# The attention layers' normalisation applied on ScalarE instead of VectorE

### What is the reference?

```python
def _layernorm(x, axis=-1, eps=1e-05):
    m = jnp.mean(x, axis=axis, keepdims=True)
    v = jnp.var(x, axis=axis, keepdims=True)
    return (x - m) / jnp.sqrt(v + eps)

x = _layernorm(x + _L0_gnn_ref(x, adj, ...))       # 12-head attention masked by adj, no output projection
x = _layernorm(x + _L1_gnn_ref(x, adj, ...))       # 12-head attention, adj as bias, o @ Wo.T + bo
x = _layernorm(x + _L2_gnn_ref(x, adj, ...))       # two graph-convolution sub-layers, no heads
x = _layernorm(x + _L3_gnn_ref(x, adj, adj, ...))  # as L1, bias adj + adj
```

### What was edited?

In the attention layers the last step of the normalisation, (y - mean) * rstd, moves from two VectorE instructions for each graph to two ScalarE instructions computing rstd*y + (-mean*rstd). They stand at step 7 of ScalarE's program, behind the step's `L_pT` eviction and ahead of its `L_oT` eviction. GpSimd gets two more small instructions at step 4: -mean, and its product with rstd. VectorE gets one more wait, before its first statistics of a graph, for the shift of the graph before. Layer L2 keeps the old form.

```diff
--- before.py
+++ after.py
@@ -116,6 +116,7 @@
     def __init__(self, sb, name):
         self.stats, self.mv = sb(name + "stats", [P, QT, 6]), sb(name + "mv", [P, QT, 2])
         self.var, self.rstd = sb(name + "var", [P, QT]), sb(name + "rstd", [P, QT])
+        self.shift = sb(name + "shift", [P, QT])
 
 
 class Layer:
@@ -395,7 +396,7 @@
                 fold_half.per = fold_done.per = H if L.proj else 0
                 edge_ready.per = rstd_ready.per = 1
                 edge_step.per = 2 if L.n == 0 else 0
-                var_ready.per = 1
+                var_ready.per = 3
                 pt_act.per, pt_dve.per = (H, 0) if L.proj else (H // 2, H // 2)
             else:
                 x_full.per, proj_hi.per, proj_free.per = KC, KC, KC
@@ -634,8 +635,21 @@
 
                 wait_apart(pool, ln_step, ln_step.at(g, measured))
                 g_.tensor_scalar(norm.var[:], norm.mv[:, :, 1], 1.0, eps, ALU.mult, ALU.add).then_inc(var_ready.h, 1)
+                if L.attn:
+                    shift(L, norm, g)
+                    return
                 pool.wait_ge(var_ready.h, var_ready.at(g, first + 1))
                 g_.tensor_tensor(norm.rstd[:], norm.var[:], root[:], ALU.pow).then_inc(rstd_ready.h, 1 + more)
+
+            def shift(L, norm, g):
+
+                pool.wait_ge(var_ready.h, var_ready.at(g, 1))
+                wait_apart(pool, y_ready, y_ready.at(g, 0))
+                g_.tensor_scalar(norm.shift[:], norm.mv[:, :, 0], -1.0, 1.0, ALU.mult, ALU.mult
+                                 ).then_inc(var_ready.h, 1)
+                g_.tensor_tensor(norm.rstd[:], norm.var[:], root[:], ALU.pow).then_inc(var_ready.h, 1)
+                pool.wait_ge(var_ready.h, var_ready.at(g, 3))
+                g_.tensor_tensor(norm.shift[:], norm.shift[:], norm.rstd[:], ALU.mult).then_inc(rstd_ready.h, 1)
 
             def half(L, i, b, prev, cur, nxt):
                 for s in range(H):
@@ -1010,6 +1024,14 @@
                             act.wait_ge(ptp_full.h, ptp_full.at(graph(i, n), h + 1))
                             a_.activation(L.pT[:, (H * (n % GP) + h) % NPT, :, :].rearrange("p k n -> p (k n)"),
                                           pt_ps[h % 2][:], ACT.Copy).then_inc(pt_act.h, 1)
+                        if is_graph(i, b - 2) and s == APPLY:
+                            norm = L.norms[0]
+                            wait_apart(act, rstd_ready, rstd_ready.at(graph(i, b - 2), 1))
+                            for q in range(QT):
+                                tile = L.y[:, QT * (b % GP) + q, :]
+                                ins = a_.activation(tile, tile, ACT.Identity, scale=norm.rstd[:, q:q + 1],
+                                                    bias=norm.shift[:, q:q + 1])
+                            ins.then_inc(y_ready.h, 1)
                         at = head_at(i, b, s, LAG_PV, prev, cur)
                         if at and at[1] % J == J - 1:
                             n, gr = at[0], at[1] // J
@@ -1204,6 +1226,8 @@
                             q = s - 1 - SUM
                             if L.proj:
                                 dve.wait_ge(att_free.h, att_free.at(gpp, 2 * QT + q + 1))
+                            if q == 0:
+                                dve.wait_ge(rstd_ready.h, rstd_ready.at(gpp, 0))
                             ending.statistics_of(q, L.y[:, QT * ppb + q, :])
                         if is_graph(i, b - 2) and SUM <= s < SUM + QT:
                             q = s - SUM
@@ -1222,9 +1246,6 @@
                                             wait=False)
                         if is_graph(i, b - 2) and s == SUM + QT:
                             assert ending.n == L.steps
-                        if is_graph(i, b - 2) and s == APPLY:
-                            wait_apart(dve, rstd_ready, rstd_ready.at(gpp, 1))
-                            apply(ppb)
                         if prev and s == NAT:
                             hs = slice(H * pb, H * pb + H)
```

### What did one profiled run look like?

One profiled execution on the slowest core, in us unless ns is written; L12 is line 12 of the kernel. 1 busy time (PEld: TensorE's weight loads), 2 busy tenths in 40 slices (PEclk: granted clock), 3 DMA queues, 4 the chain that ended last, 5 costly groups with the idle time before them and its releaser, 6 DMA issues. The chain is left out here.

```text
span 3869.8 us, 101279 instructions
## 1 busy us (share of the span) xinstructions
PE 3591.7 (93%) x27136; PEld 3210.7 (83%) x27136; DVE 2930.6 (76%) x10264; ACT 2454.0 (63%) x7832; POOL 1910.6 (49%) x2700
## 2 busy tenths in 40 slices
PE   7999999987999999997899999999996999999998
PEld 6888888876888888886789988888985888888887
DVE  5777777775767767777588888888885777777776
ACT  5777877876877877877233333233324888878786
POOL 2222222224666666665355555555553666666665
PEclk9999999998999999999899999999997999999999
DMA  5555555545454454453201111111103454545453
GB/s 146 125 130 134 130 124 140 132 106 138 116 126 114 117 123 115 117 126 98 70 29 33 33 33 33 33 33 33 33 22 82 111 133 108 135 110 133 113 129 89
DMA packets 193871, 375.44 MB, mean 97 GB/s; under 512 B 25520, under 2 KB 132272, under 8 KB 193712
## 3 DMA queue, kind: packets, MB, share of 16 engines
q1 hardware_dynamic: 193712, 373.79, 39.7%
HBM read 96.87 MB, written 50.33 MB: 38 GB/s over the span
## 5 line engine op out<-in xcount | busy, mean ns | idle before, releaser
L1185 DVE CUSTOM_DVE_ANT_0 L_shifted<-scores,L_edge 128x256 f32<-128x256 f32 x2304 | 876.7, 421 | 689.7 <-PE scores L762 564.7
L996 ACT ACTIVATE L_probs<-L_shifted,L_negmax 128x256 f32<-128x256 f32 x2304 | 1144.3, 501 | 103.4 <-DVE L_negmax L1185 95.7
L648 POOL TENSOR_TENSOR L_fold<-L_shifted 128x256 f32<-128x256 f32 x768 | 573.2, 746 | 564.0 <-DVE L_negmax L1185 525.1
L711 PE MATMUL proj<-L_xT,L_w_hi 128*128 128x256 f32 x3456 | 719.5, 305 | 111.4 <-DVE L_xT L1141 106.7
L711 PEld LDWEIGHTS proj<-L_xT,L_w_hi 128*128 128x128 f32 x3456 | 562.9, 201 | 178.6 <-DVE L_xT L1141 130.2
L785 PE MATMUL probsT<-ident,L_probs 128*128 128x128 f32 x4608 | 698.0, 274 | 5.5 <-ACT L_pT L1011 3.1
L711 PE MATMUL proj<-L_w_hi,L_xT 128*128 128x384 f32 x2304 | 657.4, 348 | 0.0
L679 POOL TENSOR_TENSOR L_hp<-L_hp,L_rows 128x384 f32<-128x384 f32 x384 | 416.8, 1091 | 458.6 <-ACT L_hp L1047 458.0
L1011 ACT ACTIVATE L_pT<-probsT 128x512 f32<-128x512 f32 x960 | 559.4, 583 | 4.2 <-PE probsT L785 3.9
L785 PEld LDWEIGHTS probsT<-ident,L_probs 128*128 128x128 f32 x4608 | 537.4, 141 | 8.1 <-issue 5.2
L762 PE MATMUL scores<-L_kq_stack 96*128 96x256 f32 x2304 | 512.3, 304 | 10.8 <-DMA L_kq_stack<-L_kq_parts 7.9
(11 more groups left out here) (108 smaller groups left out, 6404.6 us busy)
## 6 DMA issues: line engine op xcount, KB each, us to landing
L_kq_stack<-L_kq_parts SPq DMA_DIRECT2D x1152, 192.0 KB, 4.0
x_after<-y SPq DMA_DIRECT2D x96, 384.0 KB, 4.2
x_tiles<-x_after SPq DMA_DIRECT2D x96, 384.0 KB, 3.2
adj_tiles<-adj SPq DMA_DIRECT2D x128, 256.0 KB, 3.3
x_tiles<-x SPq DMA_DIRECT2D x32, 384.0 KB, 3.3
out<-y SPq DMA_DIRECT2D x32, 384.0 KB, 4.2
stage<-L_gnn_Wk SPq DMA_DIRECT2D x3, 576.0 KB, 7.9
stage<-L_gnn_Wq SPq DMA_DIRECT2D x3, 576.0 KB, 7.5
```

The costliest lines, as they stand in the source:

```text
L648: g_.tensor_tensor(L.fold[:], L.shifted[:, h % NSH, :, 0:N // 2], L.shifted[:, h % NSH, :, N // 2:N], ALU.add).then_inc(fold_half.h, 1)
L711: mm = t_.matmul(ps, lhsT(a, c), rhs(b, c), start=n == 0, stop=n == len(terms) - 1)
L996: ins = a_.activation(L.probs[:, s % NPB, q, :], L.shifted[:, s % NSH, q, :], ACT.Exp, scale=-1.0, bias=L.negmax[:, H * b + s, q:q + 1], a ...
L1185: ins = v_.tensor_tensor_reduce(L.shifted[:, h % NSH, q, :], sc_ps[h % 2][:, N * q:N * q + N], L.edge[:, QT * (n % GP) + q, :], 1.0, FMAX, ...
```

### How long did it take before?

| what | value |
|---|---|
| time, median of 3 runs | 3869.3 us (3868.15 to 3872.35) |
| profiled execution | 3871.51 us, span 3869.8 us |
| TensorE matmul busy | 3591.7 us, 93% |
| VectorE busy | 2930.6 us, 76% |
| ScalarE busy | 2454.0 us, 63% |
| GpSimd busy | 1910.6 us, 49% |
| normalisation's last step (`y<-y,L_out_mv,L_out_rstd`) | 256 instructions, median 475 ns; 64 of them in L2 |

### Did it help?

The kernel now needs 2.8% more time.

| | before | after |
|---|---|---|
| median, us | 3868.7 (4 runs, 3863.7 to 3872.4) | 3977.6 (4 runs, 3976.9 to 3980.5) |
| ratio to before | | 1.0284, 95% interval 1.0266 to 1.0302 |
| span of the profiled execution, us | 3869.8 | 3975.2 |
| packets on instruction queue q14 | 117 | 183 |

What follows compares the result with a forecast made beforehand. TensorE was taken to bound the attention stages. Its wait for L_oT, 13 to 32 us, plus 2 us at layer ends made 15 to 34 us, less what later waits absorb: 3887 us, range 3862 to 3906 us.

Steps and rivals of the forecast that it cites:

- a plain bound by TensorE: Attention stages: TensorE taken as the limit, busy 729 of 800 us in the second layer, 625 of 650 in the fourth.
- TensorE stands still for about 0.2 to 0.5 us: Transposes of L_o in layers with output projection: second half waits for the later eviction L_oT; 64 graphs, 13 to 32 us.
- I estimated 0.85 to 1.0 us for two: ScalarE ahead of L_oT: two 128x384 normalisation instructions, 0.85 to 1.0 us, so the eviction ends about 1384.9 instead of 1384.0.
- Taking them away lengthens VectorE's idle time; I count nothing for it: VectorE's two normalisation instructions, 1.03 us a graph: removal starts the mask step 0.7 us sooner, lengthens idling; counted as nothing.
- The rival that would have made it faster: All 96 graphs: earlier mask step brings TensorE 0.2 us, transposes' wait stays hidden; 3850 us; chance of faster by over 0.2%: 0.12.
- GpSimd ends well before ScalarE wants it: GpSimd's two small added instructions, about 0.2 us, were to end well before ScalarE needs them.
- The end of a layer: At each layer's end, GpSimd's instructions and the slower hand-over were to add about 0.7 us, 2 us in all.
- In the first layer I expect no change: First layer: TensorE's wait for L_oT in the transposes isn't there, so no change was expected.

### Why was the prediction wrong?

The forecast was 3887 us, from a term of 15 to 34 us, with a range up to 3906 us; the change measured 3977.6 us against 3868.7 us.

- **The main cause, absent from the prediction: VectorE's loop code is loaded again in every pass of the last layer.** For taking VectorE's instructions away the prediction counted nothing; its sum had only ScalarE's and GpSimd's new work. This is the step that failed. The change shortens VectorE's program and so moves its loops. In the last layer the loop came to lie where each pass loads code: 46 packets on the instruction queue in 600 us where there were none, and VectorE idle up to 6.7 us at the start of a pass with nothing to wait for, two of the packets falling into such a gap. With 32 waits that do nothing, executed once in front of that layer, the changed kernel took 3893.6 us in place of 3977.6: 84 of the 109 us. The Trainium skill's page Runtime: NRT & Kernel Launch, section Instruction fetch mechanics, says that a taken branch whose target is no longer held must fetch it before execution goes on. The trace agrees with that: the gap stands right behind the branch. It doesn't agree with the page's blocks of 256 instructions: 11 loop positions in the two projecting layers and 4 in the convolution layer, moved by the change or by waits, sort by blocks of 128, and by blocks of 256 they don't.
- **The same thing was in the kernel before, with the other sign.** Its second layer alternated between 27.9 and 29 to 32 us a graph. The change moved that loop to a harmless place. With both loops of the kernel before put in harmless places by 128 waits, it took 3845.4 us, a ratio of 0.9933, some 23 to 27 us less; the second layer's loop alone became 28 us shorter, and the waits cost up to 5 us themselves. The prediction read the unevenness of the second layer, TensorE busy 729 of 800 us against 625 of 650 in the fourth, as a plain bound by TensorE. In the second layer the waits of the kernel before had VectorE idle 43.5 us on "issue" between 1050 and 1750, which needed an explanation.
- **"TensorE stands still for about 0.2 to 0.5 us" in the transposes of L_o: right mechanism, undersized.** It stood still 0.52 us in the timeline and 0.56 on average (33.7 us in 60 waits), and the interval between graphs grew from 27.9 to 28.6 us. With the eviction put ahead of the normalisation the time fell from 3893.6 to 3852.4 us, 41 us against the predicted 13 to 32 us.
- **The term that was mis-sized is ScalarE's instruction: I estimated 0.85 to 1.0 us for two, and they took 1.30 us.** One takes 0.70 us (median of 192). I had sized it by an eviction without per-partition operands. The trace of before had the price of one such operand: an eviction of 128x256 took 0.384 us as a plain copy and 0.473 us with a bias per partition. Two of them, scale and bias, are 0.18 us more. By the Trainium skill's page ScalarE: Activation LUTs, section What ACT_TABLE_LOAD costs, an instruction takes 186 ns + 0.833 ns per element of a row + 93 ns for each such operand; as an estimate, 692 ns for this one, and the trace agrees with 700.
- **"Taking them away lengthens VectorE's idle time; I count nothing for it": held for the freed time, and not for the shorter program, which is the main cause above.** With code loading out of both kernels' second and fourth layers and the eviction first, the changed kernel took 3852.4 us and the kernel before 3845.4 us. VectorE's 101 us of freed time bought next to nothing: a graph took 27.86 us in those loops against 27.92, 4 us over both.
- **The rival that would have made it faster, the mask step 0.7 us sooner reaching TensorE, did not occur:** with the eviction first the interval per graph is 27.86 us, against 27.92 with the normalisation on VectorE.
- **"GpSimd ends well before ScalarE wants it": held in the steady loop,** where the eviction's order alone restored 27.9 us. The end of a layer was undersized: for the slower hand-over there the prediction had 0.7 us a layer, 2 us in all. The last three intervals of the second and of the fourth layer came to 50.1 and 50.0 us in the changed kernel, against 47.6 and 47.7 us in the kernel before with harmless loops, 2.4 us each.
- **"In the first layer I expect no change": not borne out.** Its first 28 intervals came to 734.4 us in the changed kernel and 735.3 to 738.3 in its three versions with waits alone. They came to 730.3 us in the kernel before and 727.6 to 728.4 in its two versions with waits, and to 731.2 us with the eviction put first. That is 4 to 11 us more, most of it gone with the order. These are single profiles, and what waits there isn't shown.

The account: 84 us code loading in the last layer, minus 23 to 27 us of it that left the second, plus 41 us that the eviction's order takes back, 4 of them in the first layer, makes 98 to 102 of 109 us. The remaining 7 to 11 us are about what the kernel with evictions first still loses against the kernel before with harmless loops: 7 us by medians, 13 us by the ratios to their own runs of before. Between these two, the last three intervals are longer by 3 us in the second layer (50.7 against 47.6) and by 3 us in the fourth (50.5 against 47.7), and the first layer's 28 intervals by 4 us (731.2 against 727.6). Against that stand the 4 us that both loops gained, and the waits, of which the kernel before had 128 and the other 32. The rest was not isolated.

### What carries over to other kernels?

An edit that adds or removes instructions moves all later code of that engine. In a loop of some hundred instructions per engine, look after every change at the instruction queue by layer and at idle time put down to "issue" at the start of a pass. The queue is the surer sign: with 96 waits in front of the last layer it had 50 packets there, and no idle time was put down to "issue". If they differ, pad the program outside the loops until they agree, before judging the edit. When work moves to an engine with a low total, what counts is what stands behind it in that engine's order at that spot: work that nobody awaits soon belongs behind an eviction that TensorE awaits. Per-partition scale and bias operands on ScalarE have a price of their own, about 0.09 us each here.

### What was not expected of the hardware?

- Instruction loading is visible as packets of 8.2 KB: 46 to 60 in a window of 600 to 700 us when a VectorE loop of 331 to 338 instructions lay badly, 0 or 1 when it lay well. Waits that moved the loop and did nothing else made them come and go. Its price per pass ran from 0.8 us to 6.5 us, and why it is so much smaller at one position stays open.
- In the unchanged convolution layer the loading cost nothing. The changed kernel has 57 such packets there between 2050 and 2800 where the kernel before had none, and VectorE idle on "issue" for 20.3 us in 12 waits of up to 1.9 us and 4.6 us in 12 more, yet the intervals stay at 33.0 us a graph. That something other than VectorE is waited for there is the likely reason, and no run tested it.
- VectorE's gap of 6.69 us starved TensorE for 4.05 us, and behind that TensorE's granted clock was at 0.50 (1.2 GHz) in the windows from 3529 to 3537; two matmuls of 128x256 took 0.63 us there against 0.40 us at full clock.
